# Attention denominators: powers of every fourth off-diagonal step summed by DMA before TensorE reduces them

## What was changed

Off the diagonal, in chunks 2 to 7, every step with i % 4 == 2 leaves out its denominator products. GpSimd issues a DMA instead that brings the step's powers (128 partitions x 2048 f32) into a buffer of its own: the chunk's first one copies, the later ones add to what is there, each after the one before has landed. At the chunk's last step TensorE multiplies that sum with ones, into the same PSUM sums. A buffer of powers may be written again when its numerators are done and, for such a step, its DMA has landed. Powers have 16 buffers, so eight steps are kept. The transfers for packing, spreading and storing, and the loads of MLP weights that are surveyed, move from GpSimd to SyncE, among its loads in one order by step. All four groups are written out, without a loop.

```diff
-        SQBUF, POWBUF = 8, 12
+        SQBUF, POWBUF = 8, 16
...
+        power_sum = [sb(f"power_sum{i}", [P, HPG, CHUNK]) for i in range(2)]
...
+        by_dma = [st for st in range(S) if st not in diagonals and steps[st][0] >= 2 and steps[st][1] % 4 == 2]
+        summed = [j for j in range(NCH) if any(steps[st][0] == j for st in by_dma)]
...
-            group(0)
-            with eng.Fori(1, NG) as g:
+            for g in range(NG):
                 group(g)
...
+        def wait_sum(eng, g, st):
+
+            par = steps[st][0] % 2
+            same = [m for m in by_dma if steps[m][0] % 2 == par]
+            wait(eng, sum_landed[par], (g * len(same) + up_to(same, st)) * 16)
+
         def wait_powers_free(eng, g, st):
 
-            wait(eng, step_used, g * S + (st - POWBUF // HALVES + 1))
+            before = st - POWBUF // HALVES
+            wait(eng, step_used, g * S + (before + 1))
+            if before in by_dma:
+                wait_sum(eng, g, before)
+            elif before + S in by_dma and not is_first(g):
+                wait_sum(eng, g - 1, before + S)
...
         @block.sync
         def _(sp):
...
+            def pack(g, j):
...
+            def spread(g, j):
...
+            def store(g, j):
...
+            def load_weights(g, t):
...
             def group(g):
...
+                for _, stage, n, back in by_time(inside + (first if is_first(g) else later)):
+                    stage(g - back, n)
...
+                if st in by_dma:
+                    mm.then_inc(step_used, 1)
 
             def denominators(g, st):
 
                 j, i = steps[st]
                 n0 = first_query(st)
+                if st in by_dma:
+                    return
+                if j in summed and st == chunk_end[j]:
+                    wait_sum(pe, g, max(m for m in by_dma if steps[m][0] == j))
+                    for hh in range(HPG):
+                        mm = pe.matmul(sums_ps(j)[hh * D:(hh + 1) * D, 1, :], ones[:, :], power_sum[j % 2][:, hh, :],
+                                       start=False, stop=False)
+                    mm.then_inc(sum_used, 1)
...
         @block.gpsimd
...
-            def pack(g, j):
...
-            def spread(g, j):
...
-            def store(g, j):
...
-            def load_weights(g, t):
...
+            def add_up(g, st):
+                j = steps[st][0]
+                mine = [m for m in by_dma if steps[m][0] == j]
+                wait_powers(pool, g, st)
+                if st == mine[0]:
+                    wait(pool, sum_used, g * len(summed) + (summed.index(j) - 1))
+                    pool.sem_inc(dma_open, 1)
+                    pool.dma_start(power_sum[j % 2][:, :, :], both(powers, st, POWBUF)).then_inc(sum_landed[j % 2], 16)
+                else:
+                    wait_sum(pool, g, mine[mine.index(st) - 1])
+                    pool.sem_inc(dma_open, 1)
+                    pool.dma_start(power_sum[j % 2][:, :, :], both(powers, st, POWBUF),
+                                   accum_op=ALU.add).then_inc(sum_landed[j % 2], 16)
 
             def group(g):
-                for _, stage, n in events:
-                    stage(g, n)
+                for st in by_dma:
+                    add_up(g, st)
```

More of the change, by code:

```diff
@@ L589, in attention_phase @@
         totals_taken = sem("totals_taken")
+        sum_landed = [sem(f"sum_landed{i}") for i in range(2)]
+        sum_used = sem("sum_used")
         att_ready = sem("att_ready")
@@ L680, in attention_phase @@
         block = ctx.enter_context(nc.Block())
+        LAST_START = chunk_end[NCH - 2] + 1
         @block.sync
         def _(sp):
-            def group(g):
[L685 to L702, removed]
@@ new lines, in load_queries, with load_keys @@
+            def load_queries(g, c):
+                wait(sp, q_free, g * NCH + (c + 1 - QBUF))
+                sp.sem_inc(load_open, 1)
+                for a, part in enumerate(Q_PARTS):
+                    if not (is_first(g) and c == 0):
+                        sp.dma_start(q_stack[c % QBUF][a * D:(a + 1) * D, :, :],
+                                     q_src[part, g, :, :, c * CHUNK:(c + 1) * CHUNK]).then_inc(q_loaded[c % QBUF], 16)
+            def load_keys(g, c):
+                wait(sp, kv_free, g * NCH + (c + 1 - NCH))
+                sp.sem_inc(load_open, 1)
+                sp.dma_start(v_grp[:, c * BPC:(c + 1) * BPC, :],
+                             v_src[g, :, c * BPC:(c + 1) * BPC, :]).then_inc(v_loaded[c], 16)
+                for a, part in enumerate(K_PARTS):
+                    if not (is_first(g) and c == 0):
+                        sp.dma_start(k_stack[c][a * D:(a + 1) * D, :, :],
+                                     k_src[part, g, :, :, c * CHUNK:(c + 1) * CHUNK]).then_inc(k_loaded[c], 16)
@@ new lines, in pack @@
+            def pack(g, j):
+                par = j % 2
+                sp.wait_ge(totals_taken, g * NCH + (j + 1))
+                sp.sem_inc(load_open, 1)
+                for h in range(HPG):
+                    sp.dma_start(den_packed[par][h * D:(h + 1) * D, :],
+                                 totals[par][h * D:h * D + 1, 1, :].rearrange("o (a b) -> o a b", b=PACK)).then_inc(packed[par], 16)
+            def spread(g, j):
+                par = j % 2
+                sp.wait_ge(inverse_ready, g * NCH + (j + 1))
+                sp.sem_inc(load_open, 1)
+                sp.dma_start(inv_scr[par].rearrange("h (a b) -> (h a) b", b=PACK), inv_packed[par][:, :]).then_inc(inverse_stored[par], 16)
+                sp.wait_ge(inverse_stored[par], (g * (NCH // 2) + (j // 2 + 1)) * 16)
+                sp.sem_inc(load_open, 1)
+                for h in range(HPG):
+                    sp.dma_start(inv_den[par][h * D:(h + 1) * D, :],
+                                 inv_scr[par, h:h + 1, :].broadcast_to([D, CHUNK])).then_inc(inverse_loaded[par], 16)
@@ new lines, in store @@
+            def store(g, j):
+                sp.wait_ge(att_ready, g * NCH + (j + 1))
+                sp.sem_inc(load_open, 1)
+                sp.dma_start(att_dst[g, :, j * CHUNK:(j + 1) * CHUNK], att[j % 2][:, :]).then_inc(att_stored[j % 2], 16)
+            def load_weights(g, t):
+                wait(sp, surveyed, (g * 3 + t) * PIECES)
+                sp.sem_inc(load_open, 1)
+                sp.dma_start(weights[:, :, :], quarters[t][g]).then_inc(weights_loaded, 16)
+            ends = [(at - 2, pack, j) for j, at in enumerate(PACKED_AT)]
@@ new lines, in _, with by_time @@
+            ends += [(at + 0.5, spread, j) for j, at in enumerate(PACKED_AT)]
+            ends += [(at + 0.5, store, j) for j, at in enumerate(NORMAL_AT)]
+            surveys = [(at - 9.5, load_weights, t) for t, at in enumerate(SURVEY_AT)]
+            after = [event for event in ends if event[0] >= LAST_START]
+            inside = [(at, stage, n, 0) for at, stage, n in ends if at < LAST_START]
+            inside += [(at, stage, n, 0) for at, stage, n in surveys]
+            def by_time(events):
+                return sorted(events, key=lambda event: event[0])
@@ new lines, in _ @@
+            first = [(chunk_end[c - 2] + 1.5 if c > 1 else -20 + c, load_queries, c, 0) for c in range(NCH)]
+            first += [(chunk_end[c - 2] + 1.6 if c > 1 else -20 + c + 0.5, load_keys, c, 0) for c in range(NCH)]
+            later = [(chunk_end[c - 2] + 1.5 if c > 1 else (0.6 if c == 1 else LAST_START - S + 1.5), load_queries, c, 0) for c in range(NCH)]
+            later += [(LAST_START - S + BPC * c + BPC - 1 + WEIGH_LAG + 1.5, load_keys, c, 0) for c in range(NCH)]
+            later += [(at - S, stage, n, 1) for at, stage, n in after]
@@ L709, in _ @@
             sp.dma_start(first_att, att_scr.rearrange("(g p) n -> p g n", p=P)[:, :, 0:CHUNK]).then_inc(first_att_loaded, 16)
+            for _, stage, n in by_time(after):
+                if n < NCH - 1 or stage is store:
+                    stage(NG - 1, n)
             sp.wait_ge(first_att_loaded, 16)
+            for i in range(2):
+                sp.wait_ge(att_stored[i], NG * NCH // 2 * 16)
         @block.tensor
@@ L897, in _ @@
-            events += [(at - 9.5, load_weights, t) for t, at in enumerate(SURVEY_AT)]
-            events.sort(key=lambda event: event[0])
+            def add_up(g, st):
[11 more added lines that the diff above has]
+                                   accum_op=ALU.add).then_inc(sum_landed[j % 2], 16)
@@ L900, in group @@
             def group(g):
-                for _, stage, n in events:
-                    stage(g, n)
+                for st in by_dma:
+                    add_up(g, st)
             groups(pool, group)
-            store(NG - 1, NCH - 1)
             pool.wait_ge(own_ready, 6)
             pool.partition_all_reduce(keep["sizes"][:, :], own_max[:, :], channels=P, reduce_op=RMAX).then_inc(sizes_ready, 1)
-            for i in range(2):
-                pool.wait_ge(att_stored[i], NG * NCH // 2 * 16)
```

## The program it belongs to

```python
a = einsum('bhnd,bhmd->bhnm', q, k) ** 4      # q, k: rope, then layernorm
a = tril(a)
denom = sum(a, axis=-1, keepdims=True)
out = einsum('bhnm,bhmd->bhnd', a / denom, v)
```

## Where the time went without the edit

| | us |
|---|---|
| median of 3 runs | 3007.42 (3003.86 to 3009.76) |
| the profiled execution's own time | 3000.15 |
| its span in the trace | 2998.3 |
| TensorE busy in the span | 2850.1 (95%) |
| VectorE busy | 2104.2 (70%) |
| ScalarE busy | 1736.6 (58%) |
| GpSimd busy | 467.2 (16%) |
| granted TensorE clock, mean | 0.981 of full speed |

### One profiled run, no edit

The page is one execution under the profiler, slowest core; times in us unless marked ns, Lnnn a source line. Parts: engine busy times, 40 slices in busy tenths (PEclk is TensorE's granted clock), DMA queues, the critical chain, the costliest instruction groups (busy, mean ns, idle before and its releaser), DMA issues. The chain is left out here.

```text
span 2998.3 us, 63589 instructions
## 1 busy us (share of the span) xinstructions
PE 2850.1 (95%) x25008; PEld 1346.6 (45%) x25008; DVE 2104.2 (70%) x2208; ACT 1736.6 (58%) x2204; POOL 467.2 (16%) x486
## 2 busy tenths in 40 slices
PE   6999889999999999999999995899999999999997
PEld 4888633334444334444444432344444444444443
DVE  4777678888988878888888884774546464555553
ACT  3767578888888888888888873522222222222221
POOL 2888821100211011100211000100000000000000
PEclk9999989999999999999999997999999999999999
DMA  4334441202321122110312003201011010101000
GB/s 156 104 110 115 115 105 49 72 16 51 81 61 48 27 65 71 48 41 27 88 54 72 23 10 106 87 22 43 1 43 43 1 43 0 43 1 43 0 15 15
DMA packets 170769, 158.36 MB, mean 53 GB/s; under 512 B 86096, under 2 KB 135744, under 8 KB 170496
## 3 DMA queue, kind: packets, MB, share of 16 engines
q1 hardware_dynamic: 152288, 112.27, 13.6%
q0 software_dynamic: 18208, 42.21, 4.4%
HBM read 111.97 MB, written 42.20 MB: 51 GB/s over the span
## 5 line engine op out<-in xcount | busy, mean ns | idle before, releaser
L825 ACT ACTIVATE squares<-pair_ps 128x1024 f32<-128x1024 f32 (+3 forms) x1152 | 1074.3, 963 | 210.3 <-PE pair_ps L736 189.3
L958 DVE TENSOR_TENSOR powers<-squares 128x2048 f32<-128x2048 f32 x404 | 914.4, 2286 | 161.0 <-ACT squares L825 158.2
L756 PE MATMUL pair_ps<-powers,v_grp 128*32 128x512 f32 (+3 forms) x4608 | 562.5, 559 | 18.6 <-ACT squares L825 16.4
L764 PE MATMUL pair_ps<-powers,ones 128*32 128x512 f32 (+3 forms) x4608 | 560.2, 557 | 0.0
L1304 ACT ACTIVATE silu<-ring,unscale 128x512 f32<-128x512 f32 x128 | 87.8, 686 | 534.8 <-PE ring L1201 534.8
L1201 PE MATMUL ring<-hT_mid,w_gate 128*128 128x512 f16 x1536 | 358.7, 384 | 21.4 <-DVE hid L1413 12.2
L1201 PE MATMUL ring<-hT_mid,w_up 128*128 128x512 f16 x1536 | 352.4, 379 | 0.0
L1215 PE MATMUL y_ps<-w_down,kept 128*128 128x512 f16 x1536 | 340.5, 382 | 10.6 <-DVE kept L1453 10.6
L1413 DVE SCALAR_TENSOR_TENSOR hid<-ring,unscale,silu 128x512 f32<-128x512 f32 x128 | 95.9, 749 | 297.2 <-ACT silu L1304 297.2
L736 PE MATMUL pair_ps<-q_stack,k_stack 128*32 128x512 f16 (+3 forms) x4096 | 295.5, 359 | 1.1 <-ACT squares L825 0.9
L736 PEld LDWEIGHTS pair_ps<-q_stack,k_stack 128*32 128x32 f16 x4096 | 120.1, 97 | 302.2 <-issue 272.6
(11 more groups left out here) (154 smaller groups left out, 3145.8 us busy)
## 6 DMA issues: line engine op xcount, KB each, us to landing
k_stack<-qk_scr SPq DMA_DIRECT2D x112, 128.0 KB, 4.7
x_in<-in_x SPq DMA_DIRECT2D x32, 256.0 KB, 3.0
v_scr<-v_out SPq DMA_DIRECT2D x32, 256.0 KB, 2.6
qk_scr<-qk_round SPq DMA_DIRECT2D x32, 256.0 KB, 2.6
qk_scr<-qk_rest SPq DMA_DIRECT2D x32, 256.0 KB, 2.8
first_q<-qk_scr SPq DMA_DIRECT2D x64, 128.0 KB, 3.4
v_grp<-v_scr SPq DMA_DIRECT2D x32, 256.0 KB, 5.0
q_stack<-qk_scr SPq DMA_DIRECT2D x64, 128.0 KB, 3.0
```

The lines of the kernel that those rows point to most:

```text
L756: mm = pe.matmul(sums_ps(j)[hh * D:(hh + 1) * D, 0, n0:], v_grp[:, i, hh * D:(hh + 1) * D], both(powers, st, POWBUF)[:, hh, n0:], start=(i ...
L764: mm = pe.matmul(sums_ps(j)[hh * D:(hh + 1) * D, 1, n0:], ones[:, :], both(powers, st, POWBUF)[:, hh, n0:], start=(i == 0), stop=(st == ch ...
L825: act.activation(half(squares, u, SQBUF)[:, :, n0:], score_ps(u)[:, :, n0:], ACT.Square).then_inc(squares_ready, 1)
L958: dve.tensor_tensor(pw[:, :, :], sq[:, :, :], sq[:, :, :], ALU.mult).then_inc(dve_powers, 1)
```

## Forecast, written ahead of the run

TensorE was taken to set the attention's pace: 3007 - 72 (denominator products saved) + 12 (VectorE and ScalarE catching up) = 2947 us, between 2922 and 3030 us; chances 0.70 faster, 0.06 within 0.2%, 0.24 slower.

## Measured

The edit saved 2.6% of the run time.

The kernel after the change takes 2927.8 us (2927.47 to 2931.22, 4 runs) beside 3006.38 us (3003.86 to 3009.76) for the kernel before, measured with it: ratio 0.9741, 95% interval 0.9727 to 0.9756, which is 78.6 us less. The spans in the two traces are 2998.3 and 2925.7 us.

A forecast was written before the change was run, and what follows sets the result against it.

The forecast's parts named there:

- The term of 72 us: Attention, TensorE: 84 sets of denominator products remain saved, 0.86 us each, 72 us, all on TensorE's path.
- 0.89 of the stretch: Attention: VectorE and ScalarE keep 254 us of work in a stretch shrinking from 300 to about 285 us; TensorE still leads.
- The 12 us given back: Attention: steps without denominators bunch the scores; about 12 us given back for VectorE and ScalarE catching up.
- Writing out the groups: Three boundaries between attention groups: writing them out is worth a few us at most.
- The transfers keep up: Attention: a 1 MB sum costing no more than a plain load's 7.2 or 8.4 us fits four steps of 9.5 us.
- The fear: Attention: accumulating transfers take twice 7.2 us, 1555 us against at most 1414; VectorE, then TensorE wait; about 3080 us; slower 0.24.
- The short transfers behind the inverses: Attention: the new transfers lengthen short hops behind the denominators' inverse; VectorE's few per cent of idle time takes that up.
- The deeper buffers: Attention: eight buffered steps were counted as slack for the sums' transfers; no time was given.

The follow-up runs named there:

- run 8: Not a run label: in "its scores run 8 us longer", "run" is a verb; the kernel meant is the change with sums switched off, 2992.88 us.

## Review

### Why the prediction was right

**The main cause.** TensorE sets the pace of the attention, and it makes fewer products. Of every fourth step off the diagonal, 108 in all, it no longer makes the denominators, and it makes 24 sets on the sums instead: 84 x 0.86 = 72 us less. With the sums switched off and all else of the change kept, the kernel took 2992.88 us; with them, 2927.8, so they are worth 65 us of the 78.6. With the transfers kept and the products put back on TensorE it took 3001.87, 74 us more than with the change: here only the products differ, and 72 was the forecast.

**The term of 72 us** was read from one step: denominators from 1401.06 to 1401.92, 0.86 us, with TensorE never idle in a step of 2.58. In the trace after, four steps take 9.46 us, which is 4 x 2.58 - 0.86. With the products of the 108 steps left out and nothing in their place and no transfers, the kernel took 2902.53 us: 90 us went, close to 93. A product removed was worth its full time, because the engine it was removed from was the limit and stayed the limit (294 of 300 us busy, VectorE 268, ScalarE 263; the forecast had put VectorE at 0.89 of the stretch, and 268 of 300 is 0.89).

**The 12 us given back** to VectorE and ScalarE were not there. The forecast took the bunched scores for a cost and set 12 us against the saving, a size worked out from no row. TensorE's waits for ScalarE and VectorE in the attention came to 20.9 us before the change and 17.5 after it. Between the run with the sums switched off and the one with the products left out and no transfers they grew from 15.8 to 17.7 us, so by these waits bunching the scores cost about 2 us. A likely reason is that ScalarE has three score buffers and TensorE multiplies four steps behind the scores, so that a burst can be made up within the next step; no run varied either. This step of the prediction failed, and it is about half of the 19 us by which 2947 was too high.

**Writing out the groups** was put at a few us at most, and the sum that gave 2947 has no term for it. Alone it took the kernel from 3003.8 to 2994.25 us, ratio 0.9966 (0.9953 to 0.9978). At the loop's first return TensorE stood idle for 2.47 us and then worked through a step in 4.28 us in place of 2.58; at the second it stood idle for 1.91 us. These 9.5 us are about the other half of the error.

**The transfers keep up.** The fear was that an add of 1 MB takes twice a plain load's 7.2 us, and the time would come to about 3080 us. An add lands in 8.3 us at the median, a copy in 5.1, beside 9.46 us that four steps give; neither VectorE nor TensorE waited for a landing. The mechanism of the fear is real: with twice as many steps summed by DMA the kernel took 3551.71 us, the adds one behind the other every 8.2 us and TensorE waiting 237 us for them at the chunks' ends. The change lies on the good side by about 1.2 us per add at the median. The Trainium skill, "Collectives: The Full Stack", section "The bandwidth ceiling: the fold count and why AG ≠ RS ≠ AR", says of the ReduceScatter collective that it runs at about half the rate of AllGather since its add reads two sources where a copy reads one. The transfers here are ordinary ones within SBUF, which that section does not measure; their two medians, 8.3 and 5.1 us, are a ratio of 1.6 and agree in direction, and no run tested the reason.

**What the transfers cost** was put at nothing as long as they keep up. It is about 5 to 9 us, and it made the error smaller: 5 by the run that leaves the products out (25 us below the change, of which 21 are the products on the sums), 9 by the run that makes the sums without using them. One part can be seen: at the start of the block after the attention TensorE waits 13.3 us in the kernel after the change and 7.9 us in both runs without the transfers. Why it does is not shown. The short transfers behind the inverses are lengthened, as the forecast said, the spread of the inverses from 2.0 to 5.6 us at the median, and VectorE waits 24.1 us for them in 21 waits, beside 7.0 us before. VectorE has idle time to take that, and the traces do not show how much of it reaches TensorE.

**The deeper buffers** played no part: with 12 buffers of powers in place of 16 the kernel took 2926.54 us. VectorE then waits 22 us for landings, in nine waits, and the time does not show them.

So the account is: 72 us of products, 9.5 of the loop, 1.4 of the rest of the change without sums (not told from noise), less 5 to 9 for the transfers, 74 to 78 us, beside 78.6 measured. The 1.4 us are the balance of two larger parts, seen in the traces of the run with the groups written out and of the one with all but the sums: in the second TensorE waits 13.7 us less at the start of the next block, and its scores run 8 us longer, with 8.5 us of waiting for queries in between. The move of the small transfers from GpSimd to SyncE is the likely cause of both and was not run alone; the forecast has no term for it.

### What to carry to other kernels

Work can be moved from the engine that sets the pace to the DMA engines where the operation is a plain sum. Here that was worth nearly the full time of the instructions removed, so read that time from two consecutive starts and not from the length of a row (0.86 us here, and not 1.05). What decides is the pace of the chain of adds against the period in which the steps come: measure one add and leave a margin. With twice as many steps on the chain, which needed 8.2 us where the steps gave 4.3, the loss was 548 us against a gain of 79. Before giving back part of a saving to the other engines, look for a row that gives it a size, such as how long the leading engine waits for them.

### What the runs showed of the hardware

- Adds of 128 x 2048 f32 within SBUF, each waiting for the one before, follow each other every 8.2 us where every second step is summed, about 1.05 MB / 8.2 us = 128 GB/s of summands; in the kernel after the change one lands in 6.9 to 13.2 us, a copy of the same size in 4.6 to 7.4.
- Beside these transfers a small one is slower: 64 KB took 5.6 us to land at the median, and 2.0 in the run with the sums switched off.
- The return of a loop of this length cost TensorE 2 to 4 us both times: once 1.91 us of idle time, and once 2.47 us and then matmuls of 603 ns on average in the two first score groups, where 379 is usual, in a stretch (1084 to 1100 us) with a granted clock of 0.89 where the written-out kernel has 1.00.
- In the run with every second step summed, TensorE's granted clock fell to 0.86 over the attention, and its products on the sums took 1061 ns at the median, after waits for the sums of up to 15.0 us, where they take 592 in the run with twelve buffers. From 2350 to 2360 us, where the last of them ran, the granted clock was 0.50, the lower of its two levels (1.2 GHz).
